# Metaformer layer with routed experts: gates and first weighted product ahead of the statistics, two PE transpositions and silu moved

## The chip, the cores and the metric

The kernel runs on one core of one Trainium2 chip. The metric is the device time of one execution in microseconds (us), lower is better. Engines are named as the profile names them: PE (matrix products and transpositions), PEld (its weight loads), DVE and ACT (elementwise work), POOL (GpSimd), SP (issues the loads and stores).

## What is computed

The input has 4 images of 128 channels and 128 x 128 pixels, in float32. Each pixel is a token of 128 channels. Two steps follow each other:

```python
# conv block on channel-normalised x, once plain and once with h and w swapped, summed
t = _ln(t, ln0_g, ln0_b)
y1 = _ln(t, ln1_g, ln1_b)
t = t + jnp.einsum('btc,oc->bto', jax.nn.sigmoid(y1) * y1, W_out)
y2 = _ln(t, ln2_g, ln2_b)
wht = jnp.einsum('btc,oc->bto', y2, W_whiten)
k = jnp.square(jax.nn.relu(jnp.einsum('btc,hc->bth', wht, W_key)))
kv = jnp.einsum('bth,ch->btc', k, W_value)
r = jax.nn.sigmoid(jnp.einsum('btc,oc->bto', wht, W_recep))
t = t + r * kv
...
x = x + out1 + out2
# experts: the two best of 8 for each token, on the normalised token, weighted
router_probs = jax.nn.softmax(x @ router_w + router_b, axis=-1)
top_p, top_i = jax.lax.top_k(router_probs, K)
expert_out = jnp.einsum('bnd,edc->bnec', x, expert_w) + expert_b
out = x + weighted sum of the two chosen experts
```

All operations work on single tokens, so the kernel computes the conv block once and doubles it.

## The kernel before

The tokens are cut into 128 groups of 512 (four tiles of 128 tokens). Nothing is passed from one group to another, but eight groups are in work at a time: in step s the kernel loads and turns group s + 1, works on the first norm of group s, the attention-like part (z1, silu, att, t1) of s - 1, the key block (z2, four key products, relu, square, recep) of s - 2, value, gated_kv and x1 of s - 3, router and experts of s - 4, sums over experts of s - 5 and s - 6, and the output of s - 7. Each engine has its own list of instructions in the order of its `step(s, q)`, and semaphores tie the lists together. Nine steps are unrolled ahead of a loop with four steps in its body (29 rounds, 116 steps), and the rest after it.

The order on each engine within a step, as far as the change touches it:

- PE (L368 to L488): turn x_in; value product in four blocks (L388), with the turns of z3 and z2 after its first and second block; router (L411, L412), which needs z3_lo; turn z1 (L365 by `turn`); four key blocks, each three matmuls (L335 to L337), of which the first needs z2_lo and block 1 the router's logits read out of its bank; the turn of gated_kv after key block 0; att (L456), which needs silu; recep; eight expert blocks c = 0 to 7 (also L335 to L337) into a ring of four banks, so that block c waits for the weighted product of block c - 4; the turn of y_sum stands behind block 3 (`Y_TURN`).
- DVE (L691 to L817): centred (L697, waits for POOL's rstd), statistics of x_tok (`bn_stats`, L649), z3_lo (L707), t0 (L713), z2_lo (L720), gated_kv (L728), logits, statistics of t0, top values and indices, x1 (L751), then t1 (L769), which waits for att; more `bn_stats`; then the chain from sums to var_eps (`statistics_sums`, `statistics_terms`, `statistics_variance`, L658 to L679), interleaved with one_hot (L783), top_prob (L787, L788), their product (L794) and gates (L800); then seven of the eight weighted products (L815), each 128 x 512. The eighth, c = 1 (`SCALAR_CHUNK`), is done by ACT.
- ACT (L504 to L595): z3_hi, z2_hi (L516), z1 (L498), silu (L528), four relu (L535) each followed by the square of the one before (L540), tanh for the gates (L545, after square 1: `TANH_BLOCK` is 2), the recep tanh, its weighted product (L561), y_out, z3, z2 in two halves with x_tok between them.
- POOL (L840 to L886): y_sum (L849), DMA sums over experts, carried (L858, waits for t1), then powers for rstd after var_eps (L866, L875), whose results ACT needs for z3 and z2.

z_lo in a row is z3_lo (L707) or z2_lo (L720), `bank<-ident,z` is the turn of z1, z2 or z3, `t` is t0 or t1.

Of the kernel before, what the change touches and what calls it, by code (L numbers as in the profile page):

```python
# [31 lines left out]
P = 128  # L32
TILES = 4
# [4 lines left out]
ALU = mybir.AluOpType  # L38
# [8 lines left out]


X, T0, T1, X1 = range(4)
Y_TURN = 3  # L50

GATED_TURN = 0

Z3_TURN, Z2_TURN = 0, 1

TANH_BLOCK = 2

SCALAR_CHUNK = 1

# [1 line left out]
def metaformer_layer(  # L61
# [37 lines left out]
    with ExitStack() as ctx:  # L99
# [141 lines left out]
        def live(g):  # L241

            return 0 <= g < GROUPS if isinstance(g, int) else True
# [88 lines left out]
        def _(pe):  # L332
# [35 lines left out]
            def step(s, q):  # L368
# [43 lines left out]
                        last = pe.matmul(both_parts[:, 0:E], z3_lo[:, tok], rout_parts[:, 0:E], start=False, stop=True)  # L412
                    last.then_inc(router_done, 1)

                g = s - 1
                if live(g):
                    wait_for(pe, z1_ready, g)

                    wait_first(pe, (weighted_ready, s - 5, CHUNKS - 1, 0), (relu_ready, s - 3, HB, 0))
                    turn(hidden[3], lambda t: z1[:, t, :], z1_turned)  # L420

                wait_for(pe, z2_lo_ready, s - 2)
                for j in range(HB):
                    g = s - 2
# [15 lines left out]
                    if j == GATED_TURN and live(g):  # L440
                        wait_for(pe, gated_kv_ready, g)
                        wait_for(pe, z2_lo_ready, s - 2)
                        turn(turn_a, lambda t: gated_kv[:, t * P:(t + 1) * P], gated_turned)

                g = s - 1
                if live(g):
                    wait_for(pe, silu_ready, g)
                    if isinstance(g, int) and g == 0:
                        pe.wait_ge(rows_doubled, 1)

                    if live(s - 5):
                        wait_weighted(pe, s - 5, 5)
                    else:
                        wait_for(pe, t1_ready, s - 2)
                    for t in range(TILES):
                        last = pe.matmul(att[:, t * C:(t + 1) * C], silu[:, t * P:(t + 1) * P], wout[:], start=True, stop=True)  # L456
                    last.then_inc(att_done, 1)

                g = s - 2
                if live(g):  # L460
# [3 lines left out]
                for c in range(CHUNKS):  # L464
                    g = s - 4
                    if live(g):
                        t, h = divmod(c, 2)

                        if c == 0:
                            wait_first(pe, (gated_kv_ready, s - 3, 1, 0), (weighted_ready, g - 1, CHUNKS - 1, 0))  # L470
                        elif c == 1:
                            wait_first(pe, (t1_ready, s - 1, 1, 0), (weighted_ready, g - 1, CHUNKS - 1, 0))
                        elif c < 4:
                            wait_first(pe, (relu_ready, s - 2, HB, c + 1 - HB), (logits_ready, g, 1, 0))
                        else:
                            wait_weighted(pe, g, c - 4)
                        tok, cut = slice(t * P, (t + 1) * P), slice(h * TOKENS, (h + 1) * TOKENS)
                        split_product(expert_ring[c % 4][:], z3_hi[:, tok], z3_lo[:, tok], exp_hi[:, cut], exp_lo[:, cut]
                                      ).then_inc(experts_done, 1)

                    g = s - 7
                    if c == Y_TURN and live(g):
                        wait_for(pe, y_sum_ready, g)
                        wait_first(pe, (x_tok_ready, s + 1, 1, 0), (y_ready, s - 8, 1, 0))
                        turn(turn_b, lambda t: y_sum[:, t, :], y_turned)

            pe.wait_ge(ident_loaded, 16)
            pe.wait_ge(x_loaded[0], 16)  # L488
# [5 lines left out]
        def _(act):  # L494
# [8 lines left out]
            def step(s, q):  # L503
# [17 lines left out]
                    wait_for(act, z1_turned, g - 1)  # L521
                    normalise(z1, t0[:, 1 - k], T0, z1_ready)

                g = s - 1
                if live(g):
                    wait_for(act, z1_turned, g)
                    wait_for(act, att_done, g - 1)
                    act.activation(silu[:], hidden[3][:], ACT.Silu, bias=b1_col, scale=g1_col).then_inc(silu_ready, 1)  # L528

                for j in range(HB + 1):  # L530
                    g = s - 2
                    if live(g):
                        if j < HB:
                            act.wait_ge(key_done, count(g - 1, HB, j + 1))
                            act.activation(relu[:, j, :], hidden[j][:], ACT.Relu).then_inc(relu_ready, 1)  # L535
                        if j == 1:
                            wait_for(act, value_done, g - 1)
                        if j > 0:
                            act.wait_ge(relu_ready, count(g - 1, HB, j))
                            act.activation(squared[:, j - 1, :], relu[:, j - 1, :], ACT.Square).then_inc(squared_ready, 1)  # L540

                    g = s - 4
                    if j == TANH_BLOCK and live(g):
                        wait_for(act, logit_gap_ready, g)
                        act.activation(gap_tanh[:], logit_gap[:], ACT.Tanh, scale=0.5).then_inc(gap_tanh_ready, 1)  # L545
# [55 lines left out]
        def _(dve):  # L601
# [74 lines left out]
            def statistics_variance(s, lo, hi):  # L676
# [2 lines left out]
                dve.scalar_tensor_tensor(var_eps[:, rows], gap_square[:, rows], 0.25, within[:, rows], ALU.mult, ALU.add  # L679
                                         ).then_inc(var_eps_ready, 1)  # L680

            def prepare_first():

                prepare_rows()
                wait_for(dve, x_tok_ready, 0)
                tile_statistics(x_tok[:, 0], X).then_inc(bn_ready, 1)
                statistics_sums(-1, X, X + 1)
                statistics_terms(-1, X, X + 1)
                statistics_variance(-1, X, X + 1)

            def step(s, q):  # L691
                k = q % SLOTS

                if live(s):
                    dve.wait_ge(rstd_t_ready, count(s))
                    for t in range(TILES):
                        last = dve.scalar_tensor_tensor(centred[:, t, :], x_tok[:, q, t, :], neg_mean[:, X, t:t + 1], g0_row[:],  # L697
                                                        ALU.add, ALU.mult)
# [8 lines left out]
                    dve.scalar_tensor_tensor(z3_lo[:], hidden[0][:], 1.0, z3_hi[:].bitcast(F32), ALU.add, ALU.subtract  # L707
                                             ).then_inc(z3_lo_ready, 1)

                if live(s):  # L710
                    dve.wait_ge(centred_ready, count(s))
                    for t in range(TILES):
                        last = dve.scalar_tensor_tensor(t0[:, k, t, :], centred[:, t, :], rstd[:, X, t:t + 1], b0_row[:],  # L713
                                                        ALU.mult, ALU.add)
                    last.then_inc(t0_ready, 1)

                if live(s - 2):
                    wait_for(dve, z2_hi_ready, s - 2)

                    dve.scalar_tensor_tensor(z2_lo[:], turn_a[:], 1.0, z2_hi[:].bitcast(F32), ALU.add, ALU.subtract  # L720
                                             ).then_inc(z2_lo_ready, 1)

                if live(s - 3):
                    wait_for(dve, value_done, s - 3)
# [37 lines left out]
                if live(s - 4):  # L762
                    dve.wait_ge(top_index_ready, count(s - 4))
                    dve.tensor_copy(top_id[:], top_index[:, :, 0:2]).then_inc(top_id_ready, 1)

                if live(s - 1):
                    wait_for(dve, att_done, s - 1)

                    dve.tensor_tensor(t1[:], tiled(att), t0[:, 1 - k], ALU.add).then_inc(t1_ready, 1)  # L769

                if live(s - 3):
                    last_bn = tile_statistics(x1[:, (q - 3) % UNROLL], X1, range(TILES // 2, TILES))
                if live(s - 1):
# [3 lines left out]
                if rows:  # L777
                    last_bn.then_inc(bn_ready, 1)

                if live(s - 4):  # L780
                    dve.wait_ge(top_id_ready, count(s - 4))
                    for j in range(2):
                        last = dve.tensor_tensor(one_hot[:, :, j, :], expert_ids[:, 0:1, :].to_broadcast([P, TILES, E]),  # L783
                                                 top_id[:, :, j:j + 1].to_broadcast([P, TILES, E]), ALU.is_equal)
                    last.then_inc(one_hot_ready, 1)
                    wait_for(dve, gap_tanh_ready, s - 4)
                    dve.tensor_scalar(top_prob[:, :, 0], gap_tanh[:], -0.5, 0.5, ALU.mult, ALU.add)  # L787
                    dve.tensor_scalar(top_prob[:, :, 1], gap_tanh[:], 0.5, 0.5, ALU.mult, ALU.add).then_inc(top_prob_ready, 1)  # L788
                if rows:
                    statistics_sums(s, *rows)  # L790
                if live(s - 4):
                    dve.wait_ge(top_prob_ready, count(s - 4))
                    dve.wait_ge(one_hot_ready, count(s - 4))
                    dve.tensor_tensor(one_hot[:], one_hot[:], top_prob[:].unsqueeze(3).to_broadcast([P, TILES, 2, E]), ALU.mult  # L794
                                      ).then_inc(one_hot_weighted, 1)
                if rows:
                    statistics_terms(s, *rows)
                if live(s - 4):
                    dve.wait_ge(one_hot_weighted, count(s - 4))
                    dve.tensor_tensor(gates[:], one_hot[:, :, 0, :], one_hot[:, :, 1, :], ALU.add).then_inc(gates_ready, 1)  # L800
                if rows:
                    statistics_variance(s, *rows)

                g = s - 4
                if live(g):
                    dve.wait_ge(gates_ready, count(g))
                    for c in range(CHUNKS):
                        if c == SCALAR_CHUNK:
                            continue
                        t, h = divmod(c, 2)  # L810

# [111 lines left out]
```

## Time and profile before

| | us |
|---|---|
| median of three runs | 2337.93 (2336.77 to 2337.96) |
| profiled execution, its time | 2338.3 |
| its span | 2336.4 |
| PE busy | 2253.8 (96%) |
| DVE busy | 2151.4 (92%) |
| ACT busy | 1733.3 (74%) |
| POOL busy | 1132.1 (48%) |
| granted clock of TensorE, mean | 0.988 of full speed |

PE and DVE are busy nearly all the time, ACT and POOL are not. A busy share tells little by itself here, since matmul ends are modelled. How the engines wait for each other is read from the timeline of one step, in which a row has the start, the duration, engine, line, operation and, in brackets, idle time ahead of it. Equal instructions in a row are merged (x4). Consecutive starts tell how long something keeps its engine; a duration alone includes time in which the next instruction already runs.

### The profile page before, as it was taken

The page shows a single profiled execution, that of the slowest core. Times are in us where ns is not written, and L with a number is a line of the kernel's source. Part 1 is how long each engine was busy: PE and PEld are TensorE (multiplying, and loading weights), DVE is VectorE, ACT ScalarE, POOL GpSimd, SP SyncE. Part 2 cuts the span into 40 slices and gives each one's busy share as a digit, 9 for nine tenths or more (in the row PEclk, how much of TensorE's full clock was granted, in tenths as well). Part 3 has the DMA queues.
Part 4 walks back from the last instruction along what each step waited for, and adds up shares of the span by engine and source line. Part 5 has one row for each costly group of instructions (what it writes and reads, how often), then busy time and mean ns, then how long its engine had stood idle before and what let it go on. Part 6 is the DMA issues. An engine that isn't in the chain of part 4 may idle for free.

```text
span 2336.4 us, 44356 instructions
## 1 busy us (share of the span) xinstructions
PE 2253.8 (96%) x11156; PEld 1671.7 (72%) x11156; DVE 2151.4 (92%) x8234; ACT 1733.3 (74%) x3970; POOL 1132.1 (48%) x1174
## 2 busy tenths in 40 slices
PE   4999999999999999999999999999999999999995
PEld 3677777777777777777777777777777777777674
DVE  5789999999999999999999999999999999999884
ACT  3677777777777777777777777777777777777772
POOL 1345445445445545545545545545545544544453
PEclk8999999999999999999999999999999999999997
DMA  1256666666666665665665665665665665665567
GB/s 57 59 119 131 144 130 130 141 132 130 139 135 130 137 137 129 137 137 126 137 141 126 135 144 126 133 143 127 132 145 126 131 145 126 132 144 128 121 130 151
DMA packets 95495, 303.87 MB, mean 130 GB/s; under 512 B 11107, under 2 KB 13411, under 8 KB 79076
## 3 DMA queue, kind: packets, MB, share of 16 engines
q0 software_dynamic: 55296, 234.91, 52.2%
q1 hardware_dynamic: 40164, 68.58, 8.3%
q8 instruction: 12, 0.20, 0.0%
q14 instruction: 23, 0.19, 0.0%
HBM read 35.01 MB, written 33.55 MB: 29 GB/s over the span
## 4 chain that ended last, share of the span: by engine, by line
PE 74%; DVE 22%; issue 2%; DMA 1%; POOL 0%; ACT 0%; DVEq 0%; SPq 0%; POOLq 0%; ACTq 0%
PE bank L388 18%; PE bank L335 13%; PE bank L365 12%; PE bank L336 10%; PE bank L337 10%; DVE bn L649 6%; PE bank L456 5%; DVE weighted L815 4%; DVE t L769 4%; PE bank L412 2%; DVE one_hot L783 2%; PE bank L411 2%; DVE gap L658 1%; DVE one_hot L794 1%; DMA weighted<-weighted 1%
## 5 line engine op out<-in xcount | busy, mean ns | idle before, releaser
L858 POOL TENSOR_TENSOR carried<-t,x_tok 128x512 f32<-128x512 f32 x128 | 166.3, 1299 | 1066.5 <-DVE t L769 1066.5
L815 DVE TENSOR_TENSOR weighted<-bank,gates 128x512 f32<-128x512 f32 x896 | 579.9, 687 | 9.1 <-PE bank L337 0.8
L498 ACT ACTIVATE z<-t,shift,rstd 128x128 f32<-128x128 f32 x1024 | 433.0, 484 | 124.0 <-POOL shift L878 124.0
L388 PE MATMUL bank<-squared,wvalue 128*128 128x512 f32 x1024 | 506.6, 597 | 0.0
L335 PE MATMUL bank<-exp_hi,z_hi 128*128 128x512 f32 x1024 | 417.9, 408 | 18.0 <-DVE weighted L815 9.0
L337 PE MATMUL bank<-exp_hi,z_lo 128*128 128x512 f32 x1024 | 405.6, 396 | 0.0
L336 PE MATMUL bank<-exp_lo,z_hi 128*128 128x512 f32 x1024 | 404.8, 395 | 0.0
L535 ACT ACTIVATE relu<-bank 128x512 f32<-128x512 f32 x512 | 305.3, 596 | 93.2 <-PE bank L337 93.2
L839 POOL DMA_DIRECT2D weighted<-weighted x384 | 360.0, 938 | 18.8 <-DMA weighted<-weighted 16.9
L540 ACT ACTIVATE squared<-relu 128x512 f32<-128x512 f32 x512 | 308.5, 632 | 0.0
L875 POOL TENSOR_TENSOR rstd<-var_eps,minus_half 128x12 f32<-128x12 f32 (+1 forms) x129 | 290.3, 2250 | 12.6 <-DVE var_eps L679 6.4
L697 DVE SCALAR_TENSOR_TENSOR centred<-x_tok,neg_mean,g_row 128x128 f32<-128x128 f32 x512 | 288.0, 623 | 8.2 <-POOL rstd L875 4.2
L335 PE MATMUL bank<-z_hi,mix_hi 128*128 128x512 f32 x640 | 289.7, 453 | 2.9
L365 PEld LDWEIGHTS bank<-ident,z 128*128 128x128 f32 x1536 | 174.6, 142 | 161.8 <-ACT z L498 90.3
L561 ACT ACTIVATE weighted<-bank,gates 128x128 f32<-128x128 f32 x512 | 146.4, 369 | 167.3 <-DVE gates L800 167.3
L335 PEld LDWEIGHTS bank<-exp_hi,z_hi 128*128 128x128 f32 x1024 | 192.2, 188 | 89.5 <-DVE weighted L815 48.7
L365 PE MATMUL bank<-ident,z 128*128 128x128 f32 x1536 | 241.8, 281 | 12.8 <-ACT z L498 12.8
L336 PE MATMUL bank<-z_lo,mix_hi 128*128 128x512 f32 x640 | 253.9, 397 | 0.0
L337 PE MATMUL bank<-z_hi,mix_lo 128*128 128x512 f32 x640 | 252.9, 395 | 0.0
L649 DVE BATCH_NORM_STATS2 bn<-t 128x6 f32<-128x128 f32 x1024 | 221.4, 279 | 4.4
L337 PEld LDWEIGHTS bank<-exp_hi,z_lo 128*128 128x128 f32 x1024 | 192.5, 188 | 45.5
L336 PEld LDWEIGHTS bank<-exp_lo,z_hi 128*128 128x128 f32 x1024 | 193.4, 189 | 40.9
(100 smaller groups left out, 4149.6 us busy)
## 6 DMA issues: line engine op xcount, KB each, us to landing
weighted<-weighted POOLq DMA_DIRECT2D x128, 1024.0 KB, 8.4
weighted<-weighted POOLq DMA_DIRECT2D x128, 512.0 KB, 5.3
x_in<-in_x SPq DMA_DIRECT2D x128, 256.0 KB, 4.8
weighted<-weighted POOLq DMA_DIRECT2D x128, 256.0 KB, 3.3
out<-y_out SPq DMA_DIRECT2D x128, 256.0 KB, 2.0
raw_exp<-in_expert_w SPq DMA_DIRECT2D x1, 512.0 KB
keyrecep<-in_w_key_t SPq DMA_DIRECT2D x1, 256.0 KB, 2.9
wvalue<-in_w_value_t SPq DMA_DIRECT2D x1, 256.0 KB
```

The costliest lines, as they stand in the source:

```text
L335: pe.matmul(dst, lhs_hi, rhs_hi, start=True, stop=False)
L336: pe.matmul(dst, lhs_hi, rhs_lo, start=False, stop=False)
L337: return pe.matmul(dst, lhs_lo, rhs_hi, start=False, stop=True)
L365: last = pe.transpose(dst[:, i * P:(i + 1) * P], src_tile(i), ident[:])
L388: last = pe.matmul(value[:], wvalue[:, j, :], squared[:, j, :], start=(j == 0), stop=(j == HB - 1))
L498: last = act.activation(dst[:, t, :], src[:, t, :], ACT.Identity, bias=shift[:, row, t:t + 1], scale=rstd[:, row, t:t + 1])
L535: act.activation(relu[:, j, :], hidden[j][:], ACT.Relu).then_inc(relu_ready, 1)
L540: act.activation(squared[:, j - 1, :], relu[:, j - 1, :], ACT.Square).then_inc(squared_ready, 1)
L649: last = dve.bn_stats(bn[:, row, t, :], src[:, t, :])
L815: dve.tensor_tensor(weighted[:, q, h * HALF:(h + 1) * HALF, t * C:(t + 1) * C], tiled(expert_ring[c % 4]), gates[:, t, h * HALF:(h + 1) * ...
L839: pool.dma_start(weighted[:, slot, 0:n].rearrange("p e t -> p (e t)"), weighted[:, slot, n:2 * n].rearrange("p e t -> p (e t)"), accum_op= ...
L875: pool.tensor_tensor(rstd[:, lo:hi], var_eps[:, lo:hi], minus_half[:, 0:hi - lo], ALU.pow).then_inc(rstd_t_ready, 1)
```

## The change

- DVE: the two top_prob operations, one_hot and their product stand ahead of t1 and its wait for att. gates stands right behind t1. The chain of statistics is no longer interleaved, and follows the first weighted product (c = 0), in the place of the left-out c = 1. z2_lo stands ahead of t0. The wait for rstd moves from centred to t0.
- PE: the turn of z1 moves from ahead of the key blocks to behind the turn of gated_kv, after key block 0. The turn of y_sum moves from behind expert block 3 to behind att.
- ACT: silu moves behind relu 0; the tanh of the gates comes one block earlier.

```diff
-Y_TURN = 3
-GATED_TURN = 0
+GATED_TURN, Z1_TURN = 0, 0
-TANH_BLOCK = 2
+TANH_BLOCK = 1
...
 # PE, in the loop over key blocks, behind the turn of gated_kv
+                    g = s - 1
+                    if j == Z1_TURN and live(g):
+                        wait_for(pe, z1_ready, g)
+
+                        wait_first(pe, (weighted_ready, s - 5, CHUNKS - 1, 0), (relu_ready, s - 3, HB, 0))
+                        turn(hidden[3], lambda t: z1[:, t, :], z1_turned)
...
                     last.then_inc(att_done, 1)
+
+                g = s - 7
+                if live(g):
+                    wait_for(pe, y_sum_ready, g)
+                    wait_first(pe, (x_tok_ready, s + 1, 1, 0), (y_ready, s - 8, 1, 0))
+                    turn(turn_b, lambda t: y_sum[:, t, :], y_turned)
...
 # ACT, in the loop over relu and square
+                    g = s - 1
+                    if j == 0 and live(g):
+                        wait_for(act, z1_turned, g)
+                        wait_for(act, att_done, g - 1)
+                        act.activation(silu[:], hidden[3][:], ACT.Silu, bias=b1_col, scale=g1_col).then_inc(silu_ready, 1)
...
 # DVE
                 if live(s):
-                    dve.wait_ge(rstd_t_ready, count(s))
                     for t in range(TILES):
                         last = dve.scalar_tensor_tensor(centred[:, t, :], x_tok[:, q, t, :], neg_mean[:, X, t:t + 1], g0_row[:],
...
+                    wait_for(dve, gap_tanh_ready, s - 4)
+                    dve.tensor_scalar(top_prob[:, :, 0], gap_tanh[:], -0.5, 0.5, ALU.mult, ALU.add)
...
                     for c in range(CHUNKS):
                         if c == SCALAR_CHUNK:
+                            if rows:
+                                row_statistics(s, *rows)
                             continue
```

On DVE, the end of a step before, from t1 to the second weighted product:

```order
L769 TENSOR_TENSOR t<-bank,t 128x512
L649 BN_STATS bn<-x 128x6 x2
L649 BN_STATS bn<-t 128x6 x4
L783 TENSOR_TENSOR one_hot<-expert_ids,top_id 128x4x8 x2
...
L800 TENSOR_TENSOR gates<-one_hot 128x32
L679 SCALAR_TENSOR_TENSOR var_eps<-gap_square,within 128x16
L814 ISA
L815 TENSOR_TENSOR weighted<-bank,gates 128x4x128
```

And the same end of a step on DVE now, from the product of one_hot and top_prob on:

```order
L779 TENSOR_TENSOR one_hot<-one_hot,top_prob 128x64
L785 TENSOR_TENSOR t<-bank,t 128x512
L789 TENSOR_TENSOR gates<-one_hot 128x32
L650 BN_STATS bn<-x 128x6 x2
L650 BN_STATS bn<-t 128x6 x4
L814 ISA
L815 TENSOR_TENSOR weighted<-bank,gates 128x4x128
L659 TENSOR_TENSOR gap<-bn 128x16
...
L680 SCALAR_TENSOR_TENSOR var_eps<-gap_square,within 128x16
```

The first weighted product stands ahead of the statistics, and one_hot with its product ahead of t1.

On DVE at the start of a step now, behind the last weighted product:

```order
L700 SCALAR_TENSOR_TENSOR centred<-x_tok,neg_mean,g_row 128x128 x4
L650 BN_STATS bn<-x_tok 128x6 x4
L710 SCALAR_TENSOR_TENSOR z_lo<-bank,z_hi 128x512
L716 SCALAR_TENSOR_TENSOR z_lo<-bank,z_hi 128x512
L723 SCALAR_TENSOR_TENSOR t<-centred,rstd,b_row 128x128 x4
L732 SCALAR_TENSOR_TENSOR gated_kv<-gate_tanh,bank 128x512
```

Before, the four t0 operations stood between the two z_lo; now they stand between z2_lo and gated_kv.

On PE before, from the end of the router to key block 1 (the rows of other matmuls of a key block are left out):

```order
L412 MATMUL bank<-rout_parts,z_lo 128x8
...
L365 MATMUL bank<-ident,z 128x128 [waits weighted_ready]
L365 MATMUL bank<-ident,z 128x128 x3
L335 MATMUL bank<-z_hi,mix_hi 128x512 [waits z3_lo_ready,z2_lo_ready]
...
L365 MATMUL bank<-ident,gated_kv 128x128 [waits z2_lo_ready,gated_kv_ready]
L365 MATMUL bank<-ident,gated_kv 128x128 x3
L335 MATMUL bank<-z_hi,mix_hi 128x512 [waits logit_parts_ready]
```

The same place on PE now:

```order
L410 MATMUL bank<-rout_parts,z_lo 128x8
L333 MATMUL bank<-z_hi,mix_hi 128x512 [waits z3_lo_ready,z2_lo_ready]
...
L363 MATMUL bank<-ident,gated_kv 128x128 [waits z2_lo_ready,gated_kv_ready]
L363 MATMUL bank<-ident,gated_kv 128x128 x3
...
L363 MATMUL bank<-ident,z 128x128 [waits weighted_ready]
L363 MATMUL bank<-ident,z 128x128 x3
L333 MATMUL bank<-z_hi,mix_hi 128x512 [waits logit_parts_ready]
```

The turn of z1 went from ahead of key block 0 to behind the turn of gated_kv, so key block 0 follows the router.

## Rows read from the trace of the kernel before

**Rows 1.** Timeline of DVE: start, duration in us; t1 of three steps.

```profile
1209.18 0.69 DVE L769 TENSOR_TENSOR t<-bank,t 128x512 f32<-128x512 f32 x1 [0.68 <-PE bank L456]
...
1226.55 0.69 DVE L769 TENSOR_TENSOR t<-bank,t 128x512 f32<-128x512 f32 x1 [0.68 <-PE bank L456]
...
1279.47 0.69 DVE L769 TENSOR_TENSOR t<-bank,t 128x512 f32<-128x512 f32 x1 [0.67 <-PE bank L456]
```

**Rows 2.** Timeline of DVE, the step from 1209.18 on.

```profile
1210.95 0.51 DVE L783 TENSOR_TENSOR one_hot<-expert_ids,top_id 128x32 f32<-128x32 f32 x2
...
1212.12 0.17 DVE L800 TENSOR_TENSOR gates<-one_hot 128x32 f32<-128x32 f32 x1
1212.23 0.17 DVE L679 SCALAR_TENSOR_TENSOR var_eps<-gap_square,within 128x16 f32<-128x16 f32 x1
1212.43 4.54 DVE L815 TENSOR_TENSOR weighted<-bank,gates 128x512 f32<-128x512 f32 x7
1216.88 2.15 DVE L697 SCALAR_TENSOR_TENSOR centred<-x_tok,neg_mean,g_row 128x128 f32<-128x128 f32 x4
...
1219.73 0.67 DVE L707 SCALAR_TENSOR_TENSOR z_lo<-bank,z_hi 128x512 fp32r<-128x512 f32 x1
1220.33 1.12 DVE L713 SCALAR_TENSOR_TENSOR t<-centred,rstd,b_row 128x128 f32<-128x128 f32 x4
1221.37 0.68 DVE L720 SCALAR_TENSOR_TENSOR z_lo<-bank,z_hi 128x512 fp32r<-128x512 f32 x1
1221.97 0.67 DVE L728 SCALAR_TENSOR_TENSOR gated_kv<-gate_tanh,bank 128x512 f32<-128x512 f32 x1
```

**Rows 3.** Timeline of PE, the same step.

```profile
1210.14 0.39 PE L337 MATMUL bank<-exp_hi,z_lo 128*128 128x512 f32 x1
...
1212.48 0.60 PE L365 MATMUL bank<-ident,y_sum 128*128 128x128 f32 x4
1213.17 0.50 PE L335 MATMUL bank<-exp_hi,z_hi 128*128 128x512 f32 x1
...
1218.67 0.60 PE L365 MATMUL bank<-ident,z 128*128 128x128 f32 x4
...
1221.65 0.65 PE L365 MATMUL bank<-ident,z 128*128 128x128 f32 x4
1222.11 0.50 PE L335 MATMUL bank<-z_hi,mix_hi 128*128 128x512 f32 x1
...
1222.93 0.60 PE L365 MATMUL bank<-ident,gated_kv 128*128 128x128 f32 x4
1223.28 0.48 PE L335 MATMUL bank<-z_hi,mix_hi 128*128 128x512 f32 x1
...
1224.06 0.40 PE L335 MATMUL bank<-z_hi,mix_hi 128*128 128x512 f32 x1
...
1225.46 1.05 PE L456 MATMUL bank<-wout,silu 128*128 128x128 f32 x8
```

**Rows 4.** Timeline of ACT, the same step: z2's second half, z2_hi, relu, square, tanh.

```profile
1217.69 0.87 ACT L498 ACTIVATE z<-t,shift,rstd 128x128 f32<-128x128 f32 x2
...
1219.38 0.60 ACT L516 ACTIVATE z_hi<-bank 128x512 fp32r<-128x512 f32 x1 [0.35 <-PE bank L365]
...
1224.26 0.60 ACT L535 ACTIVATE relu<-bank 128x512 f32<-128x512 f32 x1 [0.53 <-PE bank L337]
1224.76 0.62 ACT L540 ACTIVATE squared<-relu 128x512 f32<-128x512 f32 x1
...
1226.27 0.20 ACT L545 ACTIVATE gap_tanh<-logit_gap 128x4 f32<-128x4 f32 x1
```

**Rows 5.** Timeline of DVE in the ramp, the statistics of step 3, back to back.

```profile
62.99 0.20 DVE L658 TENSOR_TENSOR gap<-bn 128x16 f32<-128x16 f32 x1
...
63.71 0.17 DVE L679 SCALAR_TENSOR_TENSOR var_eps<-gap_square,within 128x16 f32<-128x16 f32 x1
```

**Rows 6.** Timeline of POOL, y_sum of the same step.

```profile
1217.22 1.40 POOL L849 TENSOR_TENSOR y_sum<-weighted,x 128x512 f32<-128x512 f32 x1
```

More of the change, by code:

```diff
@@ L413, in step @@
                     last.then_inc(router_done, 1)
[L415 to L420, printed above, removed]
                 wait_for(pe, z2_lo_ready, s - 2)
@@ L479, in step @@
                                       ).then_inc(experts_done, 1)
[L481 to L485, printed above, removed]
             pe.wait_ge(ident_loaded, 16)
@@ L522, in step @@
                     normalise(z1, t0[:, 1 - k], T0, z1_ready)
[L524 to L528, printed above, removed]
                 for j in range(HB + 1):
@@ L535, in step @@
                             act.activation(relu[:, j, :], hidden[j][:], ACT.Relu).then_inc(relu_ready, 1)
+                    g = s - 1
[3 more added lines that the diff above has]
+                        act.activation(silu[:], hidden[3][:], ACT.Silu, bias=b1_col, scale=g1_col).then_inc(silu_ready, 1)
+                    g = s - 2
+                    if live(g):
                         if j == 1:
@@ L680, in statistics_variance, with row_statistics @@
                                          ).then_inc(var_eps_ready, 1)
+            def row_statistics(s, lo, hi):
+                statistics_sums(s, lo, hi)
+                statistics_terms(s, lo, hi)
+                statistics_variance(s, lo, hi)
             def prepare_first():
@@ L686, in prepare_first @@
                 tile_statistics(x_tok[:, 0], X).then_inc(bn_ready, 1)
-                statistics_sums(-1, X, X + 1)
-                statistics_terms(-1, X, X + 1)
-                statistics_variance(-1, X, X + 1)
+                row_statistics(-1, X, X + 1)
             def step(s, q):
@@ L708, in step @@
                                              ).then_inc(z3_lo_ready, 1)
+                if live(s - 2):
+                    wait_for(dve, z2_hi_ready, s - 2)
+                    dve.scalar_tensor_tensor(z2_lo[:], turn_a[:], 1.0, z2_hi[:].bitcast(F32), ALU.add, ALU.subtract
+                                             ).then_inc(z2_lo_ready, 1)
                 if live(s):
                     dve.wait_ge(centred_ready, count(s))
+                    dve.wait_ge(rstd_t_ready, count(s))
                     for t in range(TILES):
@@ L715, in step @@
                     last.then_inc(t0_ready, 1)
[L717 to L721, printed above, removed]
                 if live(s - 3):
@@ L764, in step @@
                     dve.tensor_copy(top_id[:], top_index[:, :, 0:2]).then_inc(top_id_ready, 1)
+                    wait_for(dve, gap_tanh_ready, s - 4)
+                    dve.tensor_scalar(top_prob[:, :, 0], gap_tanh[:], -0.5, 0.5, ALU.mult, ALU.add)
+                    dve.tensor_scalar(top_prob[:, :, 1], gap_tanh[:], 0.5, 0.5, ALU.mult, ALU.add).then_inc(top_prob_ready, 1)
+                    dve.wait_ge(top_id_ready, count(s - 4))
+                    for j in range(2):
+                        last = dve.tensor_tensor(one_hot[:, :, j, :], expert_ids[:, 0:1, :].to_broadcast([P, TILES, E]),
+                                                 top_id[:, :, j:j + 1].to_broadcast([P, TILES, E]), ALU.is_equal)
+                    last.then_inc(one_hot_ready, 1)
+                    dve.wait_ge(top_prob_ready, count(s - 4))
+                    dve.wait_ge(one_hot_ready, count(s - 4))
+                    dve.tensor_tensor(one_hot[:], one_hot[:], top_prob[:].unsqueeze(3).to_broadcast([P, TILES, 2, E]), ALU.mult
+                                      ).then_inc(one_hot_weighted, 1)
                 if live(s - 1):
@@ L769, in step @@
                     dve.tensor_tensor(t1[:], tiled(att), t0[:, 1 - k], ALU.add).then_inc(t1_ready, 1)
+                if live(s - 4):
+                    dve.wait_ge(one_hot_weighted, count(s - 4))
+                    dve.tensor_tensor(gates[:], one_hot[:, :, 0, :], one_hot[:, :, 1, :], ALU.add).then_inc(gates_ready, 1)
                 if live(s - 3):
@@ L778, in step @@
                     last_bn.then_inc(bn_ready, 1)
[L780 to L802, printed above, removed]
+                if rows and not live(s - 4):
+                    row_statistics(s, *rows)
                 g = s - 4
@@ L808, in step @@
                         if c == SCALAR_CHUNK:
+                            if rows:
+                                row_statistics(s, *rows)
                             continue
```

## Prediction

> **What bounds the kernel now.** I read the timeline of one step engine by engine, and give times from the start of that step's t1 add on DVE (L769, 1209.18). Each step has one such add, and it waits for PE's att product, so the distance between two of them is the length of a step: 17.37 us in this one, and 70.29 us for four, 17.57 on average [rows 1]. The loop body has four steps, and 116 steps run in it; with the unrolled ones beside it, about 120 steps hold all stages.
>
> Two chains close this step. On DVE: t1, one_hot, statistics, seven weighted products, centred, z3_lo, t0, z2_lo; z2_lo ends at 1222.05 [rows 2], and PE's first key block starts at 1222.11 [rows 3], so PE waited for it. From there PE needs 4.44 us to the next t1: 12.87 on DVE and 4.5 on PE are the step. On PE itself the reader is to see two places where it doesn't run on. The y transposition (1212.48) takes 0.69 until the next expert block starts, while the one of gated_kv takes 0.35 [rows 3]: 0.34 is a wait of expert block 4 for the first weighted product, which frees its bank and starts only at 1212.43, behind the statistics [rows 2]. The other is the wait for z2_lo. A third chain is nearly as long. The start of var_eps (1212.23) is followed by POOL's powers, then ACT's normalisation of z2, whose last pair of tiles ends at 1217.69 + 0.87 = 1218.56, 6.33 after var_eps [rows 2, 4]; PE transposes z2 from 1218.67 on [rows 3]. That is only 0.1 of slack, so whatever makes var_eps later or PE earlier turns it into a wait.
>
> **The change part by part.** *Gates and w0 ahead of the statistics.* Four kinds of small operations (top_prob twice, one_hot twice, their product) move ahead of t1, into the 0.7 us in which DVE waits for att anyway; they cost nothing there as long as that wait lasts, and their whole cost if it is gone. The gates sum goes right behind t1. Before, one_hot starts 1.77 after t1; the gates step, 0.11 long, takes its place [rows 2], so the first weighted product starts at 1.77 + 0.11 = 1.88 instead of 3.25. It needs expert block 0, which ended at 1210.53, or 1.35 [rows 3]; the y transposition now ahead of it adds the 0.35 to 0.46 that a transposition takes there, so 1.8: just in time. Expert block 4 then finds its bank free at about 2.6, while PE comes to it near 4: the 0.34 on PE is gone.
>
> The statistics now follow w0 without other work between them. One weighted product takes 4.45 / 7 = 0.64 [rows 2], so they start at 2.52. Back to back they stand in the ramp of this trace: 62.99 to 63.71, 0.72 from the first to var_eps [rows 5]. var_eps then starts at 3.24 (3.15 if the interleaved rhythm could be kept); I take 3.22, against 3.05 before. So the third chain gets 0.17 later: z2 is complete at 3.22 + 6.33 = 9.55, and PE can turn it at about 9.60.
>
> *The y transposition beside att, the z1 transposition beside gated_kv.* The work stays the same; y_sum is there since the step's start; z1, which ACT writes behind z2_hi, takes about two pairs of tiles, 1.74 [rows 4], from 10.9 on (below), and is wanted at 13.6. What goes is a change of kind on PE: the key block behind a transposition takes 0.82 or 0.78, the one behind another key block 0.70 [rows 3]. Key block 0 now follows the router directly, so 0 to 0.12 is saved; I take 0.12. For y I take nothing. PE reaches the z2 transposition 0.34 earlier than the 9.49 of before, at 9.15, and finds z2 at 9.60: the stall at expert block 4 comes back at the z2 transposition, 0.45 long. From that transposition to the next t1 PE took 1226.55 - 1218.67 = 7.88 [rows 1, 3]; now 7.76. PE's step: 9.60 + 7.76 = **17.36**.
>
> *z2_lo ahead of t0.* z2_hi starts 0.71 behind the transposition and takes 0.60 [rows 3, 4]: z2_lo can start at 9.60 + 1.31 + 0.06 = 10.97. Before, t0's 1.04 filled the time until then; now t0 comes behind, and gated_kv behind t0: 10.97 + 0.60 + 1.04 + 0.68 = 13.29 [rows 2]. The transposition of gated_kv, which never waited, now has to: 13.33, + 0.35, + 0.46 for z1 with it, + 2.18 for key blocks 1 to 3, + 1.09 from att to t1 [rows 1, 3] = **17.41**. PE alone would be at gated_kv at 9.60 + 2.98 + 0.70 = 13.28 [rows 3], so the two routes are as good as equal.
>
> *centred without its wait for rstd.* It needs the mean only. Its four tiles take 2.15 where t0, of the same shape, needs 1.12; POOL's y_sum runs meanwhile, 1217.22 for 1.40 [rows 2, 6]: one tile stands still for about 1 us. Now centred starts at 3.22 + 0.2 + 6 x 0.64 = 7.26 or a little later and, at t0's 0.26 a tile, would end 1.04 after that, while y_sum, 4.99 behind var_eps [rows 2, 6], starts at 8.2: it meets the last tile or none. What a meeting costs the two rows leave open: if both engines only slow each other, the last tile takes 0.5 instead of 0.26, and z3_lo is still done long before z2_lo's 10.97, so the step stays 17.41; if the tile stands until y_sum ends, z3_lo starts 2.51 - 0.26 behind y_sum's start [rows 2, 6], at 10.46, z2_lo at 11.06, and the step is 17.50. The Trainium skill ("SBUF — State Buffer", section "SBUF: two separate sides") is for the second: DVE with two SBUF inputs and a GpSimd operation that reads SBUF lock each other out, and the first one keeps the ports for its whole instruction. By that rule a meeting gives 17.50 and no meeting 17.41. I count no meeting, and keep 17.50 for the range.
>
> *silu behind relu 0, tanh behind square 0.* silu waits for the later z1 transposition, and key block 3 for silu: 0.78 of ACT against two key blocks, hidden. The new wait on DVE is top_prob's for tanh, with one_hot and t1 queued behind it. Key block 1 is followed by relu, square and tanh: 0.50 + 0.62 + 0.20 = 1.3 [rows 4]; from key block 1's end PE still needs 1.40 for blocks 2 and 3 and 1.09 to t1 [rows 1, 3]. That leaves more than a microsecond for 0.5 of small operations: hidden, and 0.5 late if ACT were a microsecond late.
>
> **Sum.** The longer route gives 17.41. This step is 0.20 shorter than the mean of before, and I can place little of that in the third chain: 0.04 is added for it, and 0.03 taken off, since each passing time was rounded up. I take 17.42 against 17.57: 0.15 x 120 = 18 us. The profiled execution took 2338.3 (span 2336.4), so 2320.3; the median of the runs lies 0.4 lower: **2320 us**. The change removes most of both waits on PE and gets only a quarter of it, as z2 is late instead.
>
> **The rivals.** *Faster than that: z2 is not late.* If z2 were there when PE comes, at 9.15, and gated_kv too, the step would be this step's 17.37 less 0.34 and 0.12: 16.9, or 2258. Halfway, with some of my passing times too long, 17.2: 2294. For it speaks that PE is busy nearly all the time; against it that no part of the change shortens the way from var_eps to z2.
>
> *No change: t0 and the hold in the way.* If y_sum meets an earlier tile of centred, in steps a little longer than the one read, z2_lo comes at 11.1 and gated_kv is late by as much: 17.50 to 17.58, 2333 to 2339. For it: before, one tile was held in this step as well; against: y_sum starts later and centred earlier.
>
> *Slower: the statistics behind w0, and w0 behind PE.* w0 at 1.88 needs expert block 0 at 1.80 to 1.84. Should the y transposition cost its 0.69 of before, or the block behind it start later, w0 and with it the statistics, POOL's powers, z2 and the keys go back one for one, from 0.05 on. With 0.25: 17.65, + 0.08 x 120, **2348**. For it: the statistics did not depend on any expert block before; against: the 0.69 held a wait that has another cause.
>
> **How the numbers follow.** Forecast (2308 to 2332) 0.50; faster, PE's own pace or towards it, 0.20; no change 0.15; slower 0.15. A measurement of this kernel tells about 0.2% from no change, 4.7 us. Faster 0.70, same 0.15, slower 0.15. The range reaches towards the fast rival's halfway point and to the point where the slow one has most of its price: 2288 to 2345, with some 2 in 10 outside.
>
> **What would show it.** Right: PE's gap behind the y transposition is gone; instead PE waits in front of the z2 transposition for ACT, some 0.4 per step; z2_lo on DVE waits for z2_hi; t0 stands whole behind it; var_eps starts 3.2 after t1, t1s are 17.4 apart. Wrong: w0 waits for expert block 0 (slower rival); no wait at z2's transposition (faster rival); a tile of centred held that is not the last (no change); DVE idle ahead of top_prob, with tanh as its end, which I count as hidden.

## The result, and the profile after

The changed kernel takes 2378.03 us (median of five runs, 2377.61 to 2379.59) against 2337.93: 1.0173 of the time before, 95% interval 1.0159 to 1.0187. It is slower by 40 us; 2320 was forecast, and faster. The profiled execution has a span of 2376.7. Its page says, against the table of before, that PE's work is the same and DVE is busy for longer:

```profile
span 2376.7 us, 44513 instructions
...
PE 2250.5 (95%) x11156; PEld 1664.9 (70%) x11156; DVE 2223.1 (94%) x8234; ACT 1737.9 (73%) x3970; POOL 1129.2 (48%) x1174
```

DVE's 8234 instructions are the same ones; 72 us of busy time came with their order. The granted clock of TensorE is no cause: 0.991 of full speed in this execution, 0.988 in the one before. The timeline of DVE over one step of the changed kernel answers to [rows 1] and [rows 2] (start, duration; t1 is L785 now, centred L700, z3_lo L710, z2_lo L716, t0 L723, gated_kv L732):

```profile
1211.21 0.69 DVE L785 TENSOR_TENSOR t<-bank,t 128x512 f32<-128x512 f32 x1 [0.28 <-PE bank L454]
...
1213.08 0.67 DVE L815 TENSOR_TENSOR weighted<-bank,gates 128x512 f32<-128x512 f32 x1
1213.67 0.18 DVE L659 TENSOR_TENSOR gap<-bn 128x16 f32<-128x16 f32 x1
...
1214.36 0.18 DVE L680 SCALAR_TENSOR_TENSOR var_eps<-gap_square,within 128x16 f32<-128x16 f32 x1
1214.46 4.19 DVE L815 TENSOR_TENSOR weighted<-bank,gates 128x512 f32<-128x512 f32 x6
1218.56 2.81 DVE L700 SCALAR_TENSOR_TENSOR centred<-x_tok,neg_mean,g_row 128x128 f32<-128x128 f32 x4
...
1222.09 0.67 DVE L710 SCALAR_TENSOR_TENSOR z_lo<-bank,z_hi 128x512 fp32r<-128x512 f32 x1
1222.67 0.67 DVE L716 SCALAR_TENSOR_TENSOR z_lo<-bank,z_hi 128x512 fp32r<-128x512 f32 x1
1223.27 1.12 DVE L723 SCALAR_TENSOR_TENSOR t<-centred,rstd,b_row 128x128 f32<-128x128 f32 x4
1224.32 0.67 DVE L732 SCALAR_TENSOR_TENSOR gated_kv<-gate_tanh,bank 128x512 f32<-128x512 f32 x1
...
1229.16 0.69 DVE L785 TENSOR_TENSOR t<-bank,t 128x512 f32<-128x512 f32 x1 [0.28 <-PE bank L454]
```

The step is 17.95 us; the mean of the loop's steps is 17.93 against 17.57, and 0.36 x 120 = 43 us is the loss. At the median of its trace z2_lo starts 11.46 after t1, against 12.42 before: 0.96 earlier. But from there to the next t1 it takes 6.49, against 5.16 before, 1.33 longer: PE waits for gated_kv now, which stands behind t0 and z2_lo on DVE, and z1's turn comes behind it on PE. So z2_lo came earlier, but by too little.

Up to centred the rows stand where the sum put them. Then centred takes 2.81 us from its first start to its last end, 0.7 more than in [rows 2]. The timelines of DVE and of POOL, in a window that holds one tile of centred, show where it goes:

```profile
1218.82 2.03 DVE L700 SCALAR_TENSOR_TENSOR centred<-x_tok,neg_mean,g_row 128x128 f32<-128x128 f32 x1
```

```profile
1218.47 0.92 POOL L839 DMA_DIRECT2D weighted<-weighted  x1
1219.12 1.57 POOL L849 TENSOR_TENSOR y_sum<-weighted,x 128x512 f32<-128x512 f32 x1
```

The second tile, which takes 0.34 us by itself, lasts 2.03, from 0.30 ahead of y_sum's start to 0.16 behind its end (1220.69). In the kernel before, the tile in question lasts 1.36 in the step of [rows 6]. Read tile by tile over the trace, one tile is held in each of 120 steps of either kernel, and then lasts 1.36 to 1.67 us before and 1.58 to 2.21 now. Now it is the second in 90 steps, the third in 29 and the last in one; before it was the second in 92 and the third in 28.

On PE (answers to [rows 3]) the timeline shows who pays:

```profile
1219.49 1.02 PE L386 MATMUL bank<-squared,wvalue 128*128 128x512 f32 x2
1220.74 0.66 PE L363 MATMUL bank<-ident,z 128*128 128x128 f32 x4 [0.23 <-ACT z L496]
...
1225.05 0.66 PE L363 MATMUL bank<-ident,gated_kv 128*128 128x128 f32 x4 [0.34 <-DVE gated_kv L732]
1225.54 0.60 PE L363 MATMUL bank<-ident,z 128*128 128x128 f32 x4
1225.90 0.48 PE L333 MATMUL bank<-z_hi,mix_hi 128*128 128x512 f32 x1
...
1228.07 1.05 PE L454 MATMUL bank<-wout,silu 128*128 128x128 f32 x8
```

gated_kv ends on DVE at 1224.99, 13.78 after t1, and 0.06 later PE turns it; z1's turn, three key blocks and att follow without a gap, 4.1 us to the next t1. This is the whole step: 13.84 + 4.11.

### The profile page after: what moved, and what is told of

It is laid out like the page before. It is cut to its first block, busy times and chain, and to the rows that moved or that the text cites. A ratio compares the mean times of both kernels' runs of the same rounds, so it can differ in the third digit from the quotient of the medians.

```text
span 2376.7 us, 44513 instructions
## 1 busy us (share of the span) xinstructions
PE 2250.5 (95%) x11156; PEld 1664.9 (70%) x11156; DVE 2223.1 (94%) x8234; ACT 1737.9 (73%) x3970; POOL 1129.2 (48%) x1174
## 4 chain that ended last, share of the span: by engine, by line
PE 59%; DVE 33%; issue 6%; POOL 1%; DMA 1%; ACT 1%; DVEq 0%; SPq 0%; POOLq 0%; ACTq 0%
PE bank L333 15%; PE bank L335 14%; PE bank L334 14%; DVE centred L700 13%; PE bank L363 9%; DVE t L723 5%; PE bank L454 5%; DVE bn L650 4%; DVE gated_kv L732 3%; DVE z_lo L716 2%; DVE z_lo L710 2%; DVE weighted L815 1%; PE bank L386 1%; DMA weighted<-weighted 1%; POOL rstd L875 1%
## 5 line engine op out<-in xcount | busy, mean ns | idle before, releaser
L815 DVE TENSOR_TENSOR weighted<-bank,gates 128x512 f32<-128x512 f32 x896 | 614.1, 689 | 7.9 <-PE bank L335 2.7
L333 PE MATMUL bank<-exp_hi,z_hi 128*128 128x512 f32 x1024 | 407.0, 397 | 2.0 <-DVE t L785 1.4
L839 POOL DMA_DIRECT2D weighted<-weighted x384 | 374.9, 977 | 16.4 <-DMA weighted<-weighted 15.9
L700 DVE SCALAR_TENSOR_TENSOR centred<-x_tok,neg_mean,g_row 128x128 f32<-128x128 f32 x512 | 343.6, 731 | 2.8 <-issue 2.8
L363 PEld LDWEIGHTS bank<-ident,z 128*128 128x128 f32 x1536 | 179.4, 142 | 216.7 <-ACT z L496 147.8
L496 ACT ACTIVATE z<-x,shift,rstd 128x128 f32<-128x128 f32 x512 | 211.6, 484 | 85.1 <-POOL shift L868 85.1
```

What stands on the lines that cost most here:

```text
L333: pe.matmul(dst, lhs_hi, rhs_hi, start=True, stop=False)
L363: last = pe.transpose(dst[:, i * P:(i + 1) * P], src_tile(i), ident[:])
L496: last = act.activation(dst[:, t, :], src[:, t, :], ACT.Identity, bias=shift[:, row, t:t + 1], scale=rstd[:, row, t:t + 1])
L815: dve.tensor_tensor(weighted[:, q, h * HALF:(h + 1) * HALF, t * C:(t + 1) * C], tiled(expert_ring[c % 4]), gates[:, t, h * HALF:(h + 1) * ...
L839: pool.dma_start(weighted[:, slot, 0:n].rearrange("p e t -> p (e t)"), weighted[:, slot, n:2 * n].rearrange("p e t -> p (e t)"), accum_op= ...
```

## The experiments

Each kernel is an edit of the kernel before or of the changed one; ratios are to runs of the kernel before on the same chip. The loop's mean step is read from the t1 operations of each trace. A label that begins with a builds on the changed kernel, one that begins with b on the kernel before; behind it g stands for gated_kv ahead of t0, z for z1's turn ahead of the key blocks and w for y_sum's wait.

| kernel | us | ratio, 95% interval | mean step |
|---|---|---|---|
| changed | 2378.0 | 1.0173 (1.0159 to 1.0187) | 17.93 |
| a_ysum_late | 2450.3 | 1.0483 (1.0466 to 1.0501) | 18.62 |
| b_ysum_late | 2434.4 | 1.0420 (1.0402 to 1.0437) | 18.42 |
| a_gated_first | 2336.6 | 0.9997 (0.9987 to 1.0006) | 17.59 |
| a_z1_back | 2335.6 | 0.9993 (0.9983 to 1.0002) | 17.57 |
| a_ysum_waits | 2323.0 | 0.9933 (0.9916 to 0.9950) | 17.45 |
| ag_ysum_waits | 2328.1 | 0.9958 (0.9942 to 0.9975) | 17.51 |
| az_ysum_waits | 2317.2 | 0.9913 (0.9897 to 0.9930) | 17.41 |
| b_ysum_waits | 2306.8 | 0.9869 (0.9852 to 0.9885) | 17.33 |
| a_stats_first | 2327.8 | 0.9963 (0.9950 to 0.9975) | 17.50 |
| aw_xtok | 2317.8 | 0.9922 (0.9905 to 0.9938) | 17.43 |
| azw_xtok | 2271.9 | 0.9725 (0.9709 to 0.9742) | 17.04 |
| bw_xtok | 2303.9 | 0.9863 (0.9847 to 0.9880) | 17.32 |

Theory H: the hold of centred by y_sum is on the path and costs what was lost. Theory G: the new order on PE, or t0 ahead of gated_kv, costs it by itself.

**a_ysum_late and b_ysum_late: move y_sum out of the way.** In both kernels, on POOL:

```diff
+                if live(s - 5):
+                    pool.tensor_tensor(released[:], minus_half[:, 0], minus_half[:, 0], ALU.mult)
+                    add_halves((q - 5) % UNROLL, 4, halves_added)
                 if live(s - 7):
...
                     pool.tensor_tensor(y_sum[:], ...)
-                if live(s - 5):
-                    add_halves((q - 5) % UNROLL, 4, halves_added)
```

> The changed kernel with POOL's y_sum behind the issue of the first expert sum (a tiny operation takes over the wait ahead of that issue). Theory H: the changed step is 17.95 us since one tile of centred on DVE stands still until y_sum ends, and z3_lo, z2_lo, t0, gated_kv and PE's turn of gated_kv follow it one for one. With y_sum about 1 us later no tile of centred meets it: its four tiles take 1.1 us instead of 2.7, z2_lo is set by z2_hi again, the step is about 17.4, 2310 to 2325 us. Rival G: the hold is hidden and the new order on PE (z1's turn behind gated_kv's) or the way over t0 costs it alone: no change, 2370 to 2380.

> The kernel before, with y_sum moved as in the first run. Theory H: centred's hold of 1.0 to 1.3 us is on the chain of the kernel before too (t1 to z2_lo). Without it z2_lo comes about 0.7 to 1 us earlier, until POOL's powers and z2 set the step: 17.2 to 17.35, 2295 to 2315 us. Rival G: the hold is hidden behind z3_hi and z2_hi: no change, 2335 to 2340.

Both were far off: slower by 72 and 97 us. The move went the wrong way. In a_ysum_late, the last tile of centred stands still for 2.72 us (DVE, then POOL, one step):

```profile
1224.31 2.72 DVE L701 SCALAR_TENSOR_TENSOR centred<-x_tok,neg_mean,g_row 128x128 f32<-128x128 f32 x1
```

```profile
1224.23 0.50 POOL L847 TENSOR_TENSOR released<-minus_half 128x4 f32<-128x4 f32 x1
1224.40 1.16 POOL L840 DMA_DIRECT2D weighted<-weighted  x1
1225.01 1.87 POOL L853 TENSOR_TENSOR y_sum<-weighted,x 128x512 f32<-128x512 f32 x1
```

The tile started behind the start of the tiny operation `released`, and was let go 0.16 after y_sum's end, not between the three operations of POOL. y_sum came 0.9 later than in the changed kernel, 8.8 after t1, and took the end of the hold with it. In 32 of 120 steps of this kernel no tile was caught; most of these steps are 17.4 long, with z2_lo 10.93 after t1 and a wait of 0.25 for z2_hi ahead of it: the forecast's step to a few hundredths. So the edit spoke for H by the steps in which it worked, and its total is no test of it.

**a_ysum_waits and b_ysum_waits: make the meeting impossible.** On POOL, ahead of y_sum:

```diff
                     wait_for(pool, experts_added, s - 7, 16)
+                    wait_for(pool, centred_ready, s)
```

> The changed kernel, in which POOL's y_sum also waits for the fourth tile of centred, so that the two cannot meet. Theory H, as the steps without a hold in the run before show (17.44 us, z2_lo 10.93 after t1): every step 17.4 to 17.55, 2315 to 2330 us; centred's four tiles 1.1 us; DVE waits for z3_hi and z2_hi. If a tile is held all the same, by the issue of a sum on POOL ahead of y_sum, the hold isn't y_sum's: 2350 us and more. Rival G (the new order on PE costs the time by itself): 2370 to 2380.

> The kernel before with the same wait in y_sum. Theory H: z2_lo comes 0.7 to 1.2 earlier on DVE, then POOL's powers, z2 and PE's wait at expert block 4 set the step: 17.2 to 17.35, 2295 to 2315 us. Rival: the hold is hidden behind z3_hi and z2_hi: 2335 to 2340.

Both as H expects: 2323.0 and 2306.8. No tile of centred is held in either trace. DVE in a_ysum_waits (this step's t1 is at 1218.68):

```profile
1226.04 1.13 DVE L700 SCALAR_TENSOR_TENSOR centred<-x_tok,neg_mean,g_row 128x128 f32<-128x128 f32 x4
...
1228.80 0.69 DVE L710 SCALAR_TENSOR_TENSOR z_lo<-bank,z_hi 128x512 fp32r<-128x512 f32 x1 [0.38 <-ACT z_hi L508]
1229.67 0.69 DVE L716 SCALAR_TENSOR_TENSOR z_lo<-bank,z_hi 128x512 fp32r<-128x512 f32 x1 [0.17 <-ACT z_hi L514]
```

and POOL beside it:

```profile
1226.07 0.92 POOL L839 DMA_DIRECT2D weighted<-weighted  x1
1227.35 1.26 POOL L850 TENSOR_TENSOR y_sum<-weighted,x 128x512 f32<-128x512 f32 x1 [0.36 <-DVE centred L700]
```

Four tiles take 1.13, z3_lo and z2_lo wait for ACT now, and z2_lo stands 10.99 after t1. POOL's issue of a DMA runs over the tiles and holds none. y_sum takes 1.26 instead of 1.57. One line takes 55 us from the changed kernel and 31 from the kernel before, so the hold was on both paths, and it decides the sign: with the hold gone the changed kernel is 15 us faster than the kernel before as it stood. It does not account for the whole loss. With the same line in both, the changed kernel is still 16 us slower (2323.0 against 2306.8). So of the loss of 40 some 24 us go with the hold, and 16 are the new orders' own: theory G is true for that part.

**a_gated_first and a_z1_back: shorten the way behind z2_lo.** The first has gated_kv ahead of t0 on DVE, the second z1's turn ahead of the key blocks on PE; all else is as changed, the hold included.

```diff
 # a_gated_first, DVE: the two blocks exchanged
+                if live(s - 3): ... dve.scalar_tensor_tensor(gated_kv[:], ...)
                 if live(s): ... dve.scalar_tensor_tensor(t0[:, k, t, :], ...)
-                if live(s - 3): ... dve.scalar_tensor_tensor(gated_kv[:], ...)
 # a_z1_back, PE: ahead of the loop over key blocks
+                    turn(hidden[3], lambda t: z1[:, t, :], z1_turned)
...
-                        turn(hidden[3], lambda t: z1[:, t, :], z1_turned)
```

> The changed kernel with gated_kv ahead of t0 on DVE. Theory H: PE waits for gated_kv, which stands behind t0 (1.04 us) and z2_lo. With gated_kv first PE's turn comes up to 1.04 earlier, until z2's turn or the router's logits behind t0 set the step: about 17.4, 2310 to 2330 us, although the hold of centred stays. Rival: DVE is the bound by its busy time (94%), so an exchange of two of its operations gives nothing: 2370 to 2380.

> The changed kernel with the turn of z1 back ahead of the key blocks on PE (silu and the rest as changed). Theory H: z1's turn, 0.36 us, no longer stands between the late gated_kv and att, and fits into PE's wait for z2_lo: the step is 0.3 to 0.4 shorter, about 17.55, 2325 to 2340 us. Rival: only DVE's sum counts: 2370 to 2380.

Both give back the 40 us. a_z1_back is within the range that it was given; a_gated_first is 7 us above its own, and the list of waits (us in all, times, longest) says why:

```profile
DVE t L785 <- PE bank L454: 10.4, 4, 4.9
```

t1 waited for att four times in the whole execution (ten times in a_z1_back), 128 times in the kernel before: with the hold in it, DVE's own sum is about 17.58, and an order on PE has nothing left to give. The rival that I had put down for this run, that DVE is the bound by its sum, was true from that point on.

These two keep the hold and lose nothing against the kernel before; a_ysum_waits keeps the new orders and loses nothing either. Neither theory alone explains the 40 us: the hold makes z2_lo late, the longer way behind z2_lo hands that on to t1 in full, and one of the two has to go.

**ag_ysum_waits and az_ysum_waits: the two together with y_sum's wait.**

> The changed kernel with gated_kv ahead of t0 and the same wait in y_sum. With gated_kv first the step was 17.58 and DVE never waited for att, so DVE's own sum with the hold set it. Theory H: without the hold DVE has a microsecond to spare and z2's way over POOL and ACT to PE sets the step: 17.3 to 17.4, 2300 to 2315 us. Rival: DVE's sum is the bound without the hold too: above 2330.

> The changed kernel with z1's turn ahead of the key blocks and the same wait in y_sum. Theory H: PE comes from z2's turn, 9.6 after t1, over router, z1's turn and key block 0 to gated_kv's turn at 13.75, later than gated_kv (13.3): 17.4 to 17.45, no better than with z1's turn behind it: 2315 to 2325 us. Rival (z1's turn behind gated_kv's is what costs): 0.3 a step better than the first run of this set.

az is in its range. ag is not: 2328, slower than without gated_kv's move. gated_kv, ahead of t0, is early enough to wait for the value product, and DVE stands still with t0 behind it (list of waits, as above):

```profile
DVE gated_kv L724 <- PE bank L386: 50.9, 127, 1.9
```

**a_stats_first: take the statistics back.**

```diff
-                if rows and not live(s - 4):
+                if rows:
                     row_statistics(s, *rows)
...
                         if c == SCALAR_CHUNK:
-                            if rows:
-                                row_statistics(s, *rows)
                             continue
```

> The changed kernel with one thing taken back: the statistics stand ahead of the first weighted product again (one_hot and gates stay ahead of t1 and behind it, y_sum as in the change). Theory H: var_eps and with it y_sum come 0.6 earlier against centred, so the hold still falls on a tile of centred but ends earlier: z2_lo about 11.0 instead of 11.46 after t1, the step 17.4 to 17.5, 2318 to 2332 us. Rival: the hold does not depend on where y_sum stands: 2370 to 2380.

2327.8, as H has it. The hold is still there, but it ends earlier against centred, since y_sum follows var_eps on POOL: at the median of this trace var_eps starts 2.69 after t1, not 3.15, y_sum 7.54, not 7.92, and z2_lo 11.02, not 11.46. Taking this part of the change back turns the loss of 40 us into a gain of 9. It is not the only part of which this is true: z1's turn taken back gave 42.

**aw_xtok, azw_xtok, bw_xtok: the next wait.** What is left without the hold is that PE waits for z2 (43.7 us in all in a_ysum_waits). On ACT, x_tok goes behind all of z2 (on top of a_, az_ and b_ysum_waits):

```diff
-                    normalise(z2, t1, T1, z2_ready, range(TILES // 2))
+                    normalise(z2, t1, T1, z2_ready)
...
-                    normalise(z2, t1, T1, z2_ready, range(TILES // 2, TILES))
```

> The changed kernel with y_sum's wait for centred, and on ACT x_tok behind all four tiles of z2 instead of between its halves. Theory H: without the hold z2 sets the step (PE stands 0.4 to 0.5 ahead of its turn). z2 comes 0.48 earlier, so that stall goes, z2_hi, z2_lo and gated_kv come earlier by as much: 17.0 to 17.15, 2275 to 2290 us. Rival: t0 and gated_kv behind z2_lo set the step by DVE's own sum: no change against 2323, or worse as x_tok is later: 2315 to 2330.

> The same with z1's turn ahead of the key blocks on PE (17.36 a step and 2317 us without the move of x_tok). Theory H: PE's own pace, 16.95 to 17.1: 2268 to 2285 us. Rival: as above, 2310 to 2320.

> The kernel before with y_sum's wait for centred and x_tok behind z2. PE there comes to z2's turn 0.34 later, since expert block 4 waits for the first weighted product. Theory H: z2 is then not waited for before either, so PE's wait at expert block 4 remains: 17.2 to 17.33, 2295 to 2307 us. If z2's way sets that kernel's step, 0.3 or more are gained: below 2290.

azw_xtok is the best kernel of the study, 2271.9 us, 0.9725 of the kernel before; PE is busy for 97% of its span. bw_xtok is in its range and not told apart from b_ysum_waits (0.9863 against 0.9869, with intervals that overlap), as expected where expert block 4 still waits. aw_xtok missed: 2317.8 instead of 2275 to 2290, and in the range of its rival, by which t0 and gated_kv behind z2_lo set the step. The timeline of DVE shows its step with t1 at 1213.95:

```profile
1223.61 0.87 DVE L647 BATCH_NORM_STATS2 bn<-x_tok 128x6 f32<-128x128 f32 x4 [1.17 <-ACT x_tok L589]
1224.40 0.67 DVE L707 SCALAR_TENSOR_TENSOR z_lo<-bank,z_hi 128x512 fp32r<-128x512 f32 x1
1224.99 0.68 DVE L713 SCALAR_TENSOR_TENSOR z_lo<-bank,z_hi 128x512 fp32r<-128x512 f32 x1
```

x_tok comes 0.8 later than with its old place, DVE waits 1.17 for it, and z2_lo stays at 11.04. In azw_xtok z2_lo is no earlier (10.89 at the median, 10.90 in aw_xtok), but z1's turn is ahead of the key blocks, and only key block 0 and gated_kv's turn stand behind it. So z1's turn behind gated_kv is a part of the change that costs: 46 us between these two, where the hold is gone and z2 is early, 42 with the hold, and only 6 between az_ysum_waits and a_ysum_waits, where PE waits for z2 first.

## Why the prediction was wrong

- **t1 to var_eps: right.** w0 at 1.87 (1.88 forecast), statistics at 2.46 (2.52), var_eps at 3.15 (3.22). The slower rival, w0 waiting for expert block 0, did not happen: in the whole execution DVE waited 2.7 us for it, four times.
- **PE's wait at expert block 4: right.** It is gone, and PE waits for z2 ahead of its turn instead, as forecast. The turn starts 1.25 behind the value product ahead of it; in azw_xtok, where PE does not wait there, the same two starts stand 0.86 apart. So the wait is 0.39 in this step (0.45 forecast), and 0.23 of it show as idle time.
- **centred and y_sum: this step failed.** "It meets the last tile or none" was worked out from two starts. y_sum was put at 8.2 after t1 and came at 7.91: the 4.99 from var_eps was read in one step, at the upper end of that trace (4.83 to 5.01, median 4.85), and here it is 4.76. And the start of y_sum's row was taken for the start of the hold; the tile that is held starts up to 0.48 ahead of that row. So in most steps the second tile is held, for 1.7 us more than its own time, not the last one or none.
- **What the hold costs: the size missed.** A meeting was priced at 0.09 of a step (z2_lo 11.06). z2_lo comes at 11.46, 0.49 behind the 10.97 of the sum. The price let z3_lo start 2.25 behind y_sum, as behind a held last tile and a y_sum of 1.40. It starts 2.97 behind: two more tiles follow the held one (0.52), and y_sum takes 1.57 (0.17 more).
- **From z2_lo to t1: right, and this is why the miss counts in full.** t0 and gated_kv behind z2_lo took 2.32 us to gated_kv's end (2.32 forecast), and PE from there to t1 4.17 (4.12). Put z2_lo at 11.46 into the forecast's own chain and it gives 17.90; measured are 17.95. With the meeting made impossible the mean step is 17.45, and 2323.0 us stands against the 2320 forecast. But the gain in that forecast was the hold's going and not the new orders': the kernel before without the hold takes 2306.8.
- **The rivals.** What happened is the mechanism of the "no change" rival, at a larger price than it was given (2333 to 2339), so the time lies outside the range. What spoke against it, that y_sum starts later, did not come: 7.92 after t1 at the median, 7.91 before. The hold's rule in the Trainium skill ("SBUF — State Buffer", section "SBUF: two separate sides") had been weighed as a small term; by the runs it decides the sign. The traces agree with it in that the tile stands until the other operation is done (0.16 behind y_sum's end). That the one that starts first keeps the ports fits the trace before, where the held tile starts 0.03 to 0.18 behind y_sum's row; the trace of the changed kernel doesn't show it, since there the held tile's row mostly starts ahead of y_sum's.
- **The small operations ahead of t1, silu, tanh: right.** DVE waited 3.5 us for tanh in all, and t1 still waits 0.28 a step for att.

## What to carry to other kernels

If one of four equal operations lasts several times as long as its neighbours, look for what another engine does beside it, and count that hold as a term whose place moves with any reordering of either engine. Do not count two engines' operations as passing each other by a margin of a few tenths of a microsecond read from one step: take the spread over all steps, and if the outcome hangs on it, make one of them wait for the other. A wait on the engine that has time (POOL, here idle for half of the span) can be worth more than a reordering on the one that has none. And when a forecast rests on a wait that goes away, ask what the kernel before would gain if the same wait went there: here that was more than the change.

## What the runs showed of the hardware that was not expected

- The held DVE tile starts from 0.11 us behind to 0.48 ahead of the start of y_sum's row in the changed kernel's trace (0.03 to 0.18 behind it in the trace before), and ends 0.15 to 0.16 behind y_sum's end. The row of a POOL operation does not tell when the hold begins. What begins it was not settled.
- A hold can outlast several rows of POOL: beside a 128x4 operation of 0.5 us, a DMA issue and y_sum, a tile stood still for 2.72 us in a_ysum_late. Whether it was held by each of them or by y_sum from well ahead of its row is not shown. A DMA issue alone, over four tiles, held none (a_ysum_waits).
- DVE operations with one input in PSUM were not held: where z3_lo ran beside y_sum in the trace before, four times, it took 0.69 us, and as much in b_ysum_waits, where it ran beside y_sum in 121 steps.
